# Image pairs added at a round's end and transposed in the next, image 14 alone, register values loaded sooner, spare bf16 products in late gaps

## The diff under test

In rounds that combine images, `sum_rows` moves from slots 6 and 8 to slots 10 and 11, and the three chunks move from slots 9 and 11 and the next round's slot 1 to the next round's slots 0, 2 and 4. SyncE's fetch now stands ahead of the store of the pair of images before. The counts by image get a ninth segment, so that image 14's rows are among the first 105 pairs; image 14 is fetched once those are written, into the space of `sq` and `sq2`, and only the rest and image 15 wait for all pairs. The chunks of images 12 and 13 come after the last pair. The twelve values that say how often each slot is written are loaded into registers ahead of the last fetch of an image pair. TensorE gets unused bf16 products (`keep_busy`) in the last steps of stage one and around the table. The diff leaves out the sizes that go from `GROUPS` to `COUNTS`, the buffers `sq_sq2` and `past`, and the index arithmetic of the table.

```diff
--- before.py
+++ after.py
@@ -45,8 +45,10 @@
 GROUP = 2
 GROUPS = BATCH // GROUP
 GROUP_LAG = 3
-SEGS = GROUPS + 1
+COUNTS = GROUPS + 1
+SEGS = COUNTS + 1
 MAIN_ROWS = TPI * P
...
@@ -177,10 +180,13 @@
         ysum = sums_in(cen[:, :, :].rearrange("p k n -> p (k n)"))
         ob = h12[:, :, 0:MAIN_ROWS]
         idle = w01[:, :, :, :].rearrange("p e a m -> p (e a m)")[:, 0:(EXPERTS - 1) * 2 * HIDDEN]
-        yin7 = rows_in(idle)
-        ysum7 = sums_in(idle[:, TOP * GROUP * MAIN_ROWS:])
-        ob7 = idle[:, 3 * GROUP * MAIN_ROWS:4 * GROUP * MAIN_ROWS].rearrange("p (i n) -> p i n", i=GROUP)
-        rest_at = 4 * GROUP * MAIN_ROWS
+        one_in = lambda flat: flat[:, 0:TOP * MAIN_ROWS].rearrange("p (k t d) -> p k t d", k=TOP, t=TPI)
+        one_sum = lambda flat: flat[:, 0:MAIN_ROWS].rearrange("p (t d) -> p t d", t=TPI)
+        squares = sq_sq2[:, :, :].rearrange("p k n -> p (k n)")
+        last_yin = [one_in(squares), one_in(idle)]
+        last_ysum = [ysum[:, 0, :, :], one_sum(idle[:, 2 * MAIN_ROWS:])]
+        last_ob = [squares[:, 0:MAIN_ROWS], idle[:, 3 * MAIN_ROWS:4 * MAIN_ROWS]]
+        rest_at = 4 * MAIN_ROWS
         yre = idle[:, rest_at:rest_at + TOP * RTILES * P].rearrange("p (k t d) -> p k t d", k=TOP, t=RTILES)
         yrs = idle[:, rest_at + 512:rest_at + 512 + RTILES * P].rearrange("p (t d) -> p t d", t=RTILES)
         obr = idle[:, rest_at + 768:rest_at + 768 + RTILES * P]
...
@@ -378,10 +384,10 @@
                 at = load_table(mybir.EngineType.SP, 0, g, loop)
                 for u in range(SLOTS):
                     load(g * SLOTS + u, g, u, loop, at)
-                    if u == SLOTS - 2 and m is not None and (loop or m >= 1):
-                        store(m - 1)
                 if m is not None:
                     fetch(m, loop)
+                    if loop or m >= 1:
+                        store(m - 1)
 
             for k in range(2):
                 sp.wait_ge(sent_done[k], 16 * TOP * TPI * EARLY_IMAGES // 2)
...
@@ -408,30 +414,33 @@
             at = load_table(mybir.EngineType.SP, 0, last_round, False)
             for s in range(last_round * SLOTS, PAIRS):
                 load(s, last_round, s % SLOTS, False, at)
-            fetch(GROUPS - 2, False)
-            store(GROUPS - 3)
-
             sp.wait_ge(last_step, 4)
             last = [sp.value_load(last_at[0:1, u:u + 1], min_val=32 * (TOP * TOKENS // PAIR // SLOTS),
                                   max_val=32 * (PAIRS // SLOTS + 1)) for u in range(SLOTS)]
+            fetch(GROUPS - 2, False)
+            store(GROUPS - 3)
+
+            for u in range(SLOTS):
+                sp.wait_ge(y_out[u], 32 * len(range(u, NEXT_TO_LAST, SLOTS)))
+            fetch_rows(last_yin[0], (BATCH - 2) * MAIN_ROWS, 1, last_in[0])
             for u in range(SLOTS):
                 sp.wait_ge(y_out[u], last[u])
             for k in range(TOP):
                 sp.dma_start(yre[:, k, :, :], result[k * TOKENS + MAIN:k * TOKENS + TOKENS, :]
                              .rearrange("(t p) d -> p t d", p=P)).then_inc(rest_in, 16)
-            for i in range(GROUP):
-                fetch_rows(yin7[:, :, i, :, :], (BATCH - GROUP + i) * MAIN_ROWS, 1, last_in[i])
+            fetch_rows(last_yin[1], (BATCH - 1) * MAIN_ROWS, 1, last_in[1])
 
             store(GROUPS - 2)
             sp.wait_ge(rest_done, 1)
+            sp.dma_start(ov[:, BATCH - 2, 0:MAIN_ROWS], last_ob[0]).then_inc(last_stored, 16)
+            sp.wait_ge(rest_done, 2)
             sp.dma_start(ov[:, :, MAIN_ROWS:], obr.rearrange("p (b n) -> p b n", n=REST)).then_inc(last_stored, 16)
-            for i in range(GROUP):
-                sp.wait_ge(rest_done, i + 2)
-                sp.dma_start(ov[:, BATCH - GROUP + i, 0:MAIN_ROWS], ob7[:, i, :]).then_inc(last_stored, 16)
+            sp.wait_ge(rest_done, 3)
+            sp.dma_start(ov[:, BATCH - 1, 0:MAIN_ROWS], last_ob[1]).then_inc(last_stored, 16)
             for u in range(SLOTS):
                 sp.wait_ge(y_out[u], 32 * len(range(u, PAIRS, SLOTS)))
             sp.wait_ge(stored, 16 * (GROUPS - 1))
-            sp.wait_ge(last_stored, 16 * (GROUP + 1))
+            sp.wait_ge(last_stored, 16 * 3)
 
         @block.gpsimd
         def _(pool):
...
@@ -801,8 +810,9 @@
                 dve.wait_ge(used_step, r * 2 + 2)
                 v.tensor_copy(used[:, :], usedn[:, 1, :]).then_inc(used_done, 1)
                 if isinstance(r, int):
-                    if r % 2 or r == BATCH:
-                        ins = v.tensor_copy(useds[:, min(r, BATCH - 1), :], usedn[:, 1, :])
+                    if r % 2 or r >= BATCH - 2:
+                        at = r if r < BATCH - 2 else BATCH - 1 if r == BATCH - 2 else BATCH + 1
+                        ins = v.tensor_copy(useds[:, at, :], usedn[:, 1, :])
                         if r == EARLY_IMAGES - 1:
                             ins.then_inc(used_early, 1)
                         if r == BATCH:
...
@@ -999,19 +1009,13 @@
 
             def combine(m, u, loop):
 
-                if not loop and m == GROUPS - 2:
-                    if u == 1:
-                        add_chunk(m - 1, 2, loop)
-                    elif 2 <= u <= 3:
-                        sum_rows(m, u - 2, loop)
-                    elif u >= 4:
-                        add_chunk(m, u - 4, loop)
-                elif u == 1 and (loop or m >= 1):
-                    add_chunk(m - 1, 2, loop)
-                elif u in (6, 8):
-                    sum_rows(m, (u - 6) // 2, loop)
-                elif u in (9, 11):
-                    add_chunk(m, (u - 9) // 2, loop)
+                if u in (0, 2, 4) and (loop or m >= 1):
+                    add_chunk(m - 1, u // 2, loop)
+                elif not loop and m == GROUPS - 2:
+                    if u >= 5:
+                        sum_rows(m, u - 5, loop)
+                elif u >= SLOTS - 2:
+                    sum_rows(m, u - (SLOTS - 2), loop)
 
             def pair_step(s, g, u, loop, expert, m):
                 if loop or s < PAIRS:
...
@@ -1032,27 +1036,29 @@
             over_pairs(dve, pair_step, lambda g, loop: load_table(mybir.EngineType.DVE, 1, g, loop))
 
 
+            for c in range(3):
+                add_chunk(GROUPS - 2, c, False)
+            dve.wait_ge(last_in[0], 16 * TOP)
+            v.tensor_tensor(last_ysum[0], last_yin[0][:, 0, :, :], last_yin[0][:, 1, :, :], ALU.add).then_inc(rsum_done, 1)
+            dve.wait_ge(rT_done, 1)
+            v.tensor_tensor(last_ob[0], groupP7[0], xres[:, BATCH - 2, 0:MAIN_ROWS], ALU.add).then_inc(rest_done, 1)
             dve.wait_ge(rest_in, 16 * TOP)
             v.tensor_tensor(yrs, yre[:, 0, :, :], yre[:, 1, :, :], ALU.add).then_inc(rsum_done, 1)
-            for i in range(GROUP):
-                dve.wait_ge(last_in[i], 16 * TOP)
-                v.tensor_tensor(ysum7[:, i, :, :], yin7[:, 0, i, :, :], yin7[:, 1, i, :, :], ALU.add
-                                ).then_inc(rsum_done, 1)
-            dve.wait_ge(rT_done, 1)
+            dve.wait_ge(last_in[1], 16 * TOP)
+            v.tensor_tensor(last_ysum[1], last_yin[1][:, 0, :, :], last_yin[1][:, 1, :, :], ALU.add).then_inc(rsum_done, 1)
+            dve.wait_ge(rT_done, 2)
             v.tensor_tensor(obr.rearrange("p (b n) -> p b n", n=REST), restP.rearrange("p (b n) -> p b n", n=REST),
                             xres[:, :, MAIN_ROWS:], ALU.add).then_inc(rest_done, 1)
-            for i in range(GROUP):
-                dve.wait_ge(rT_done, i + 2)
-                v.tensor_tensor(ob7[:, i, :], groupP7[i], xres[:, BATCH - GROUP + i, 0:MAIN_ROWS], ALU.add
-                                ).then_inc(rest_done, 1)
+            dve.wait_ge(rT_done, 3)
+            v.tensor_tensor(last_ob[1], groupP7[1], xres[:, BATCH - 1, 0:MAIN_ROWS], ALU.add).then_inc(rest_done, 1)
...
@@ -1139,9 +1145,13 @@
                                     start=False, stop=(k == n - 2))
                 ins.then_inc(pos_done, 1)
 
+            gaps = {BATCH + 1: 50, BATCH + 2: 50, BATCH + 3: 30}
+
             def step(s, p, loop):
                 if at := image_at(s, p, 0, loop):
                     subtract_mean(*at, loop)
+                if not loop and s in gaps:
+                    keep_busy(gaps[s], 1)
                 if not loop and s == 0:
                     keep_busy(8)
                 if not loop and s == 1:
@@ -1160,6 +1170,8 @@
                     weights()
                 if at := image_at(s, p, 1, loop):
                     conv(*at, 1)
+                if not loop and s == BATCH + 1:
+                    keep_busy(25, 1)
                 if at := round_at(s, p, 2, loop):
                     tokens(*at, loop)
                 if at := image_at(s, p, 0, loop):
@@ -1176,12 +1188,14 @@
 
 
             pe.wait_ge(used_early, 2)
-            t_.matmul(pair[1][:, 0, 0:GROUPS * EXPERTS], ones_bf[:, :], useds[:, 1:BATCH:GROUP, :], start=True, stop=True
```

(63 more changed lines are left out.)

## The program it belongs to

```python
x = x + conv_branch(layernorm_channels(x))  # depthwise 3x3, batch norm, relu, prune; 1x1, the same
t = x.reshape(B, C, H * W).transpose(0, 2, 1)
n = (t - t.mean(-1)) / sqrt(t.var(-1) + 1e-5)
top_vals, top_idx = top_k(n @ wg, 2)        # 16 experts
gate = softmax(top_vals)
for e in range(16):
    h = silu(n @ w0[e]) * (n @ w1[e])       # 128 -> 256
    out += dense_gate[..., e] * (h @ wo[e]) # 256 -> 128
x = (t + out).transpose(0, 2, 1).reshape(B, C, H, W)
```

## Baseline

| what | before |
|---|---|
| time, median of 3 runs | 632.97 us |
| the profiled execution, its own time | 631.91 us |
| its span | 630.1 us |
| busy in the span: TensorE, VectorE, ScalarE, GpSimd | 541.6, 459.1, 378.9, 427.0 us |
| 262 to 275 us (end of stage one): TensorE busy, granted clock | 4.96 us, 0.50 |
| 275 to 300 us (table, first pairs): TensorE busy, granted clock | 10.46 us, 0.58 |
| 330 to 360 us (pairs, no images combined): TensorE, GpSimd busy, clock | 30.00, 22.49 us, 1.00 |
| 420 to 450 us (pairs and images): TensorE, GpSimd busy, clock | 25.92, 18.69 us, 0.94 |
| 620 to 630.1 us (end): TensorE busy, granted clock | 3.08 us, 0.51 |

### Profiler output for the unedited kernel

How to read it: one execution, slowest core, us unless ns; L and a number is a source line. 1 busy time by engine, 2 the same in 40 slices (tenths; PEclk the granted TensorE clock), 3 DMA queues, 4 the chain that set the end, 5 groups by cost and what they waited for, 6 DMA issues and landing times.

```text
span 630.1 us, 12870 instructions
## 1 busy us (share of the span) xinstructions
PE 541.6 (86%) x3778; PEld 460.0 (73%) x3779; DVE 459.1 (73%) x1383; ACT 378.9 (60%) x1047; POOL 427.0 (68%) x443
## 2 busy tenths in 40 slices
PE   7999998888888887415999999898897989899893
PEld 5555555555555554215999999898897989899892
DVE  3599999999999998685666666474775667575673
ACT  3255555555566665344777777577575767677560
POOL 4007777777777777777777777767475767777474
PEclk9999999999999998556999999899898999999896
DMA  6699111111111111116733333637245372726528
GB/s 163 202 323 304 52 51 53 55 51 51 54 52 51 51 55 51 52 51 184 190 103 102 101 103 100 202 87 241 77 140 186 95 239 88 250 84 228 168 97 258
DMA packets 50785, 79.52 MB, mean 126 GB/s; under 512 B 13409, under 2 KB 34657, under 8 KB 50625
## 3 DMA queue, kind: packets, MB, share of 16 engines
q1 hardware_dynamic: 36384, 51.24, 26.9%
q0 software_dynamic: 13504, 27.88, 13.3%
q10 hardware_dynamic: 864, 0.00, 0.1%
HBM read 40.69 MB, written 38.41 MB: 126 GB/s over the span
## 4 chain that ended last, share of the span: by engine, by line
DVE 28%; PE 21%; issue 20%; POOL 12%; DMA 11%; ACT 4%; SPq 1%; DVEq 1%; POOLq 0%; ACTq 0%
POOL result L497 12%; DVE acc_x L723 8%; PE pair L1221 7%; DMA rows<-result 6%; PE pair L1110 4%; PE pair L1231 3%; DMA result<-padrow 3%; ACT h L546 3%; DVE mk L740 2%; PE pair L1101 2%; DVE idx L770 2%; DVE mk L730 2%; PE pair L1214 2%; DVE top L766 1%; DVE xpad L707 1%
## 5 line engine op out<-in xcount | busy, mean ns | idle before, releaser
L481 POOL DMA_INDIRECT sent<-rows,slot x192 | 188.9, 984 | 97.1 <-issue 54.6
L497 POOL DMA_INDIRECT result<-yb,acc_x x154 | 153.9, 999 | 70.9 <-issue 42.6
L1027 DVE TENSOR_TENSOR acc_x<-xpad,pair 128x512 f32<-128x512 f32 x113 | 77.6, 687 | 90.2 <-ACT xpad L646 83.9
L1221 PE MATMUL pair<-xT_hi,wup_hi 128*128 128x256 f32 x452 | 140.0, 310 | 0.0
L1221 PE MATMUL pair<-xT_hi,wup_lo 128*128 128x256 f32 x452 | 130.4, 288 | 0.0
L1221 PE MATMUL pair<-xT_lo,wup_hi 128*128 128x256 f32 x452 | 130.3, 288 | 0.0
L1101 PE MATMUL pair<-xpad,tap_diag 128*128 128x392 f32 x320 | 115.1, 507 | 14.0 <-DVE xpad L707 14.0
L1231 PE MATMUL pair<-wo_sb,acc_x 128*128 x904 | 120.4, 277 | 0.0
L1231 PEld LDWEIGHTS pair<-wo_sb,acc_x 128*128 128x128 f32 x904 | 112.1, 194 | 0.0
L646 ACT ACTIVATE xpad<-pair 128x512 f32<-128x512 f32 x113 | 67.5, 597 | 62.7 <-PE pair L1221 62.4
L1101 PEld LDWEIGHTS pair<-xpad,tap_diag 128*128 128x128 f32 x320 | 58.9, 191 | 60.4 <-DVE xpad L707 23.0
(11 more groups left out here) (191 smaller groups left out, 785.4 us busy)
## 6 DMA issues: line engine op xcount, KB each, us to landing
rows<-result SPq DMA_DIRECT2D x14, 768.0 KB, 6.2
acc_x<-sent SPq DMA_DIRECT2D x77, 130.0 KB, 2.1
xres<-in_x SPq DMA_DIRECT2D x16, 392.0 KB, 3.7
out_x<-h SPq DMA_DIRECT2D x7, 768.0 KB
padrow<-sent SPq DMA_DIRECT2D x36, 130.0 KB, 2.1
w<-in_L_ffn_w SPq DMA_DIRECT2D x2, 2048.0 KB, 13.4
sent<-rows,slot POOLq DMA_INDIRECT x192, 2.3
result<-yb,acc_x POOLq DMA_INDIRECT x154, 2.5
```

The lines of the kernel that those rows point to most:

```text
L481: g.indirect_dma_start(out=sent, out_offset=bass.IndirectOffsetOnAxis(ap=to[:, t, c:c + 1], axis=0), in_=from_[:, t, c, :], in_offset=None ...
L497: g.indirect_dma_start(out=result, out_offset=bass.IndirectOffsetOnAxis(ap=xd[v][:, h, P + 1:P + 2].bitcast(I32), axis=0), in_=yb[v][:, h, ...
L1027: v.tensor_tensor(hh[:, (u - 1) % 2, :], sg[:, (u - 1) % 2, :], upP[(u - 1) % 2][:, 1, :], ALU.mult).then_inc(h_done, 1)
L1221: ins = t_.matmul(upP[k][:, c // 2, c % 2 * PAIR:(c % 2 + 1) * PAIR], wp[:, k, chunk], xp[:, k, :, :].rearrange("p h n -> p (h n)"), start ...
```

## Expected

TensorE was taken to set the pace, stopped by waits in rounds that combine images. The terms -17.9 - 1.5 + 1.5 - 3 - 3 = -23.9 us gave 609 us, range 603 to 617.

## On the chip

Change in run time: -4.0%.

The change made the kernel faster: 610.38 us (median of 4 runs, 605.89 to 611.78) beside 635.16 us for the kernel before in the same session, a ratio of 0.960 with a 95% interval of 0.953 to 0.967. The profiled execution took 609.94 us, its span is 608.2 us (before: 631.91 and 630.1).

A forecast was written before the change was run, and what follows sets the result against it.

The forecast's parts named there:

- main term: Rounds that combine images: moving the sums to slots 10 and 11 removes TensorE's waits for xT_lo, -17.9 us.
- half clock behind the stalls: TensorE after its waits in rounds that combine images: the half clock that follows goes with them, about -1.5 us.
- paired sums: Two sums in neighbouring steps, 0.95 us each, may make xT_lo late by some tenths in each of six rounds: +1.5 us.
- gap between the stages: Between the stages: spare products in idle time keep part of TensorE's clock up, -3 of about 6 us.
- image 14: At the end: image 14 comes earlier, so two issues of about 0.45 us and 768 KB leave the path, -3 us.
- register values: Values loaded sooner: expected to bring nothing visible, with no term in the sum.
- strongest way to the other side: Fillers and paired sums hold up the chain, GpSimd takes over as limit, stalls only change their name: ending at 640 us.

## Review

### Why the prediction was right, and which of its terms were not

The forecast was 609 us (603 to 617), and 610.38 us was measured. Its main term, TensorE's 17.9 us of waits, held. The five beside it (half clock behind the stalls, paired sums, gap between the stages, image 14, register values) were all mis-sized, by 1.5 to 7 us, and part of the stalls' gain was lost again on the way to the end. These misses cancel; that the total came within 2 us is luck.

**Main cause of the measured time.** Before, VectorE's sum of two fetched images stood in its program ahead of the work for the next pair (`xT_lo`), at slots 6 and 8, where the fetch had not landed. It waited 18.7 us in six waits, and TensorE with it, 17.9 us, and then ran on at half clock for a while. With the sums at slots 10 and 11 and the chunks (the transposes and additions behind the sums) a round later, and nothing else of the change but the order of fetch and store, the kernel took 616.4 us against 631.8, a ratio of 0.975 (0.970 to 0.980); the 17.9 us of TensorE's waiting were gone and its matmuls from 400 to 580 us rose from 1384 to 1558. The Trainium skill, in "PSUM — Partial Sum Buffer", section "Engine vs sequencer instructions", says "ScalarE/VectorE/GpSimdE queues are strict FIFO"; the trace agrees, as VectorE's wait for a fetch that no pair needs became TensorE's wait in nearly its full length.

**Two remedies for one wait.** Issuing the fetch ahead of the store, alone, already gave 619.3 us (one run) and cut VectorE's waits to 10.4 us. With the sums late and the store put ahead of the fetch again, the time was 607.7 us and there was no wait. So the later slots suffice by themselves, and the order helps only while the sums come early; with the whole change and the sums back at slots 6 and 8 it took 616.5 us, with 7.9 us of waits.

**The half clock behind the stalls: forecast -1.5 us, measured about -5 us.** The 1384 matmuls before were busy for 165.0 us, and at the rate of after they take 180 x 1384 / 1559 = 159.8 us. The mean granted clock was 0.97 there and 1.00 after. With only the sums, the chunks and the order of fetch and store changed, the span from the table's product (TensorE's first one on the finished table, between the stages) to TensorE's last up product fell from 328.5 us (284.83 to 613.32) to 303.2 us (287.14 to 590.32): 25.3 us. Of that, 17.9 us are waits, some 5 us half clock, and 1.3 us the three chunks of 0.44 us that now come behind the last product.

**Two sums in neighbouring steps: forecast +1.5 us, measured none.** They were to make `xT_lo` late. TensorE has no wait for `xT_lo` behind the first pairs.

**Register values loaded sooner: the forecast said they bring nothing; this step failed.** With the whole change but the values late, the kernel took 614.9 us, a ratio of 0.971 (0.965 to 0.977) beside 0.960 (0.953 to 0.967). In the same session the whole change with only the store put ahead of the fetch again took 607.7 us. So the sooner loads brought 4.5 us by the first pair of medians, 7.2 us by the second and 5.8 to 7 us by the traces. With TensorE's last up product done 25.3 us sooner, the loads of twelve values stood alone on the path: with the sums and chunks moved and the loads where they were, they took from 589.99 to 597.7 us on SyncE, 0.64 us each, and the rest's reads came behind them at 598.2 us. From the table's product to those reads it took 328.4 us before (613.24 - 284.83), 311.1 us with only sums, chunks and order changed (598.21 - 287.14), 312.3 us with the whole change but the values late (597.82 - 285.49), and 305.3 us with the whole change. Before the change the same loads lay between the store at 604.46 us and the reads at 613.24 us, and SyncE waited only 0.4 us more for the last scatter that counts: they were hidden, so nothing in the rows of before pointed at them as a wait. That is where the gain of the stalls ended up in part: 25.3 us saved on TensorE, 17.3 us (328.4 - 311.1) at the reads.

**Image 14 fetched sooner: forecast -3 us, measured none.** The forecast took two issues and 768 KB off the path behind the last written row. With image 14's fetch waiting for all rows that count again, all else changed, the kernel took 606.9 us, ratio 0.962 (0.957 to 0.966) beside 0.960 (0.953 to 0.967). From the rest's reads to the end took 16.9 us before and 16.8 us after. Two things failed. The issues did not leave the path: after the change the rest's reads wait for no row any more but for SyncE, whose store of images 10 and 11 waits for VectorE until 588.67 us; image 14's two reads are issued next, from 589.50 to 590.99 us, and the rest's only at 591.40 us. The run with the late condition keeps this order. And the step took the landing of the last fetch for what bounds the end. In the timeline of VectorE after, the chunks of images 12 and 13 (h), which the change puts there, and image 14 stand ahead of image 15's sum (L1048), which starts with no wait for a fetch:

```profile
590.73 1.82 DVE L989 TENSOR_TENSOR cen<-rows 128x768 f32<-128x768 f32 x2
592.58 0.69 DVE L1008 TENSOR_TENSOR h<-pair,xres 128x512 f32<-128x512 f32 x1
594.08 0.69 DVE L1008 TENSOR_TENSOR h<-pair,xres 128x512 f32<-128x512 f32 x1 [0.81 <-PE pair L1208]
595.58 0.69 DVE L1008 TENSOR_TENSOR h<-pair,xres 128x512 f32<-128x512 f32 x1 [0.81 <-PE pair L1208]
596.19 0.95 DVE L1042 TENSOR_TENSOR cen<-sq_sq 128x768 f32<-128x768 f32 x1
598.11 0.96 DVE L1044 TENSOR_TENSOR sq_sq<-pair,xres 128x768 f32<-128x768 f32 x1 [0.97 <-PE pair L1248]
598.98 0.42 DVE L1046 TENSOR_TENSOR w<-w 128x256 f32<-128x256 f32 x1
599.32 0.95 DVE L1048 TENSOR_TENSOR w<-w 128x768 f32<-128x768 f32 x1
...
601.90 0.96 DVE L1053 TENSOR_TENSOR w<-pair,xres 128x768 f32<-128x768 f32 x1 [1.29 <-PE pair L1248]
```

The last addition before:

```profile
625.65 0.96 DVE L1046 TENSOR_TENSOR w<-pair,xres 128x768 f32<-128x768 f32 x1 [0.44 <-PE pair L1245]
```

The sum of image 15 starts 7.9 us behind the reads of the rest (599.32 - 591.40), where it was 9.8 us before (623.05 - 613.24), and VectorE's last addition 10.5 us behind them (601.90 - 591.40) instead of 12.4 (625.65 - 613.24). These 1.9 us do not reach the end, because GpSimd's last scatters, of rows that don't count, now run until 603.65 us, and SyncE's last wait, 2.4 us, is for them. From the issue of the last store to the end of the span it took 5.3 us (608.2 - 602.88). In the execution with image 14's fetch late, GpSimd was done at 596.67 us, the last wait was for the store, and the same stretch took 3.1 us (604.1 - 600.98). So the scatters held this end by about 2 us.

**Spare products in the gap: forecast -3 us, measured none.** They were to keep part of the clock up between the stages. Without them the kernel took 610.85 us, ratio 0.960 (0.953 to 0.967). Of the matmuls on the path, twelve for tokens went from 3.25 to 1.74 us, but the four pointwise ones stayed at 2.98 and the first pairs at half clock, and GpSimd, which scattered without a wait all through this gap, is what the second stage then runs into.

**The strongest way to the other side,** GpSimd as the new limit, the stalls only changing their name and the kernel ending at 640 us, was half true. GpSimd came level with TensorE, its waits for ScalarE falling from 30.7 to 0.6 us, and held the last 2 us; it did not cost the gain. How much it holds depends on how far behind it comes out of the first stage, in whose last 70 us it also scatters without a wait: its first scatter to `result` began 19.5 us behind the table's product with the whole change (305.67 - 286.14) and 16.2 us with image 14's fetch late (299.56 - 283.35). Why single executions differ in this is open. With a third of the up projection's matmuls left out, the kernel took 613.45 us and not some 54 us less (0.48 us in 113 pairs), and TensorE waited 33.4 us for loads whose slots scatters had to free (26.6 and 6.8 us; one run).

The sum of these, by trace: 25.3 us less for TensorE, of which 17.3 reach the reads of the rest, 5.8 more (311.1 - 305.3) by the register values, nothing by the end and the gaps, and 1.3 us more until the table (286.14 - 284.83), where stage one of single executions differs by as much: -17.3 - 5.8 + 1.3 - 0.1 at the end is the -21.9 us between the spans.

### What to carry to other kernels

A wait in the in-order program of a helper engine is a wait of the engine it feeds: put an operation that needs a transfer as many steps behind its issue as the transfer takes, here 9 us or four steps, and the order of the transfers stops mattering. When such a wait goes, look for what ran in its shadow, on every engine's queue and not only in the waits: here register loads of 8 us on SyncE, and GpSimd's scatters, took up part of the gain. And before a transfer is made smaller at the end, check whether something else would not hold the same engine by then.

### What the runs showed of the hardware that was not expected

Loading a register from on-chip memory is slow in SyncE's queue: with them alone on the path, twelve values took 7.7 us (589.99 to 597.7 us), 0.64 us each, where issuing a DMA takes about 0.45 us.

One indirect scatter of 128 rows holds GpSimd for 0.97 us in the median and 1.02 us on average (229.4 us in 226), and is followed by 0.30 us before the next; the 226 of the second stage ran from 305.7 to 603.65 us, 1.32 us each. The Trainium skill, in "Perfetto Trace Analysis", section "DMA Instruction — SWDGE (GPSIMD)", says that the profiler's end of such an instruction is the end of making descriptors and not of moving data; the trace agrees, with 2.4 us to landing in the median beside the 0.97 us of the instruction. So GpSimd's rate, 2 x (0.97 + 0.30) = 2.54 us for a pair at best and 2.64 us on average, is a floor of its own, level with TensorE's, whose step without a chunk the chain of waits after shows (transposes, up, down: 2.54 us in all; a chunk adds 0.44):

```profile
563.81 0.22 PE pair L1221 x2
564.03 1.43 PE pair L1228 x12
565.46 0.89 PE pair L1238 x8
```

TensorE's clock: behind 50 spare products, 3.3 us of idling and a few small products, four matmuls still ran at half clock (2.98 us, as without the spare products), while with 25 spare products ending 1.2 us ahead of the tokens those ran at full clock (1.74 us, and 3.25 us without the spare products).
